# Third layer's attention: the value products in two pieces of 256 queries, one behind each pair of score products

### Which function is being tuned?

```
xn = _layernorm(x, axis=-1)
s = _L2_attn_ref(xn, ...)
g = _silu(_L2_ffn_ref(xn, ...))      # experts, run in the same phase
x = x + s * g

# in _L2_attn_ref
q = q * (1.0 / jnp.sqrt(jnp.float32(hd)))
scores = jnp.einsum('bhqd,bhkd->bhqk', q, k)
attn = jax.nn.softmax(scores, axis=-1)
out = jnp.einsum('bhqk,bhkd->bhqd', attn, v)
```

### What does the change do?

The block before's values come in two pieces, queries 0 to 255 of its half behind the first pair of scores and 256 to 511 behind the second. Their planned places are 0.30 and 0.80 of a block (0.30 for all before). Only the second piece counts up `summed`, and only the first waits for the output copy and the stationary values. The last block of all stays whole; the other layers are as they were.

```diff
         def scores(pe):
-            def values(b):
+            def values(b, side=None):
                 e, kt, q0, q1 = blocks[b]
                 g, hf = batches[e]
-                if b == opens[e]:
+                if b == opens[e] and not side:
                     if e >= 1:
                         pe.wait_ge(S["o_copied"], e)
                     pe.wait_ge(S["v_ready"], g + 1)
                 pe.wait_ge(S["exped"], GH * (b + 1))
-                for a, z in pieces[b]:
+                mid = (q0 + q1) // 2
+                for a, z in pieces[b] if side is None else [((q0, mid), (mid, q1))[side]]:
                     for h in range(GH):
                         last = nc.tensor.matmul(ps_o[32 * h:32 * h + 32, a - hf * HALF:z - hf * HALF], vst[:, g % 2, kt, h, :],
-                                                prob[:, b % PROBS, h, a - q0:z - q0], start=(b == opens[e]), stop=(b == closes[e]))
-                last.then_inc(S["summed"], 1)
+                                                prob[:, b % PROBS, h, a - q0:z - q0], start=(b == opens[e] and not side), stop=(b == closes[e] and side != 0))
+                if side != 0:
+                    last.then_inc(S["summed"], 1)
...
-                    if n == (1 if paired else 3) and b >= 1:
+                    if n % 2 == 1 and b >= 1 and paired:
+                        yield values_at(b - 1) + 0.25 * (n - 1) * lasts[b]
+                        values(b - 1, n // 2)
+                    if n == 3 and b >= 1 and not paired:
                         yield values_at(b - 1)
                         values(b - 1)
```

### Where does the old version spend its time?

One profiled execution on the slowest core, in us unless ns is written; L12 is line 12 of the kernel. 1 busy time (PEld: TensorE's weight loads), 2 busy tenths in 40 slices (PEclk: granted clock), 3 DMA queues, 4 the chain that ended last, 5 costly groups with the idle time before them and its releaser, 6 DMA issues. The chain is left out here.

```text
span 4223.9 us, 77424 instructions
## 1 busy us (share of the span) xinstructions
PE 3664.7 (87%) x28760; PEld 2040.5 (48%) x28760; DVE 2647.4 (63%) x5977; ACT 2149.2 (51%) x4957; POOL 864.8 (20%) x1071
## 2 busy tenths in 40 slices
PE   5988978888989995899898898989888898888987
PEld 3655654444545543333333333345555665555565
DVE  5667646565555654777677777737555665665765
ACT  3555554554555453465565655653554554444454
POOL 1111000000010002122233132124212331431421
PEclk8999988988999898899999999999999999999999
DMA  3212311101101102111011011002120230321212
GB/s 111 61 46 43 75 27 46 40 22 44 24 18 44 29 13 85 35 32 39 18 44 32 24 39 32 23 31 63 36 72 23 61 81 8 80 60 29 56 41 54
DMA packets 149533, 183.37 MB, mean 43 GB/s; under 512 B 34568, under 2 KB 102216, under 8 KB 145832
## 3 DMA queue, kind: packets, MB, share of 16 engines
q1 hardware_dynamic: 143268, 171.01, 15.5%
q10 hardware_dynamic: 5892, 7.41, 0.7%
HBM read 91.69 MB, written 34.08 MB: 30 GB/s over the span
## 5 line engine op out<-in xcount | busy, mean ns | idle before, releaser
L1356 ACT ACTIVATE prob<-ps_st 128x512 f32<-128x512 f32 (+3 forms) x2432 | 1123.5, 510 | 1146.6 <-PE ps_st L1296 577.9
L1389 DVE TENSOR_REDUCE mhalf<-mx 128x1 f32<-128x512 f32 (+3 forms) x2064 | 1256.7, 653 | 589.1 <-PE mx L1330 316.5
L1327 PE MATMUL mx<-ks,qs 56*128 56x512 bf16 (+4 forms) x2304 | 648.7, 365 | 125.9 <-DVE g_tok L1964 52.6
L1267 PE MATMUL ps_st<-qs,ks 59*128 59x512 bf16 (+4 forms) x2432 | 678.1, 350 | 82.5 <-ACT prob L1356 69.9
L1254 PE MATMUL ps_o<-prob,vst 128*32 128x512 f32 (+3 forms) x5376 | 566.7, 504 | 2.7 <-ACT osb L1367 1.5
L1267 PEld LDWEIGHTS ps_st<-qs,ks 75*128 75x128 bf16 (+1 forms) x2432 | 206.3, 98 | 504.9 <-ACT prob L1356 356.0
L1327 PEld LDWEIGHTS mx<-ks,qs 72*128 72x128 bf16 (+1 forms) x2304 | 199.9, 100 | 390.5 <-DVE mhalf L1389 86.4
L1439 POOL COPY vst<-v_tok 128x256 f32<-128x256 f32 x48 | 19.8, 416 | 1137.9 <-PE ps_o L1254 1137.4
L3312 ACT ACTIVATE o<-ps,nm,lrq 128x128 f32<-128x128 f32 x512 | 227.1, 459 | 35.3 <-DVE nm L3427 24.0
L1274 PE MATMUL ps_st<-qx,kx 64*128 64x512 bf16 x1024 | 241.7, 386 | 0.0
L1254 PEld LDWEIGHTS ps_o<-prob,vst 128*32 128x32 f32 x5376 | 113.8, 110 | 165.7 <-issue 65.9
(11 more groups left out here) (488 smaller groups left out, 6563.1 us busy)
## 6 DMA issues: line engine op xcount, KB each, us to landing
qs<-q_scr SPq DMA_DIRECT2D x186, 96.0 KB
ks<-k_scr SPq DMA_DIRECT2D x90, 192.0 KB
lkt<-o SPq DMA_DIRECT2D x256, 64.0 KB, 2.0
lve<-lv SPq DMA_DIRECT2D x24, 512.0 KB, 4.6
lqt<-o SPq DMA_DIRECT2D x160, 64.0 KB, 2.0
tabs<-local_tables SPq DMA_DIRECT2D x4, 2048.0 KB, 8.6
k_scr<-part SPq DMA_DIRECT2D x30, 256.0 KB, 3.2
lqt<-o ACTq DMA_DIRECT2D x96, 64.0 KB, 2.1
```

Source lines behind the costliest of these rows:

```text
L1267: return nc.tensor.matmul(score_bank(GH * b + n)[:, 0:q1 - q0], ks[g % 2][row:row + R + 3, lane, kt * P:(kt + 1) * P], qs[g % 2][row:row + ...
L1327: last = nc.tensor.matmul(bank[:, j * w:(j + 1) * w], qs[g % 2][row:row + R, hf, lane, (t - 4 * hf) * P:(t - 4 * hf + 1) * P], ks[g % 2][r ...
L1356: nc.scalar.activation(prob[:, b % PROBS, h, 0:q1 - q0], ps_st[:, u % 3, 0:q1 - q0], ACT.Exp, scale=scale).then_inc(S["exped"], 1)
L1389: nc.vector.tensor_reduce(mhalf[:, hf, h0:h0 + heads, t - 4 * hf, part], bank[:, 0:heads * (k1 - k0)].rearrange("p (n w) -> p n w", n=head ...
```

### How fast was the old version?

| | |
|---|---|
| median of 3 runs | 4225.28 us (4214.74 to 4245.58) |
| profiled execution: its own time, span | 4225.9 us, 4223.9 us |
| TensorE busy over the span | 3664.7 us (87%) |
| VectorE, ScalarE, GpSimd busy | 63%, 51%, 20% |
| 2100 to 2300 us (third layer): TensorE, VectorE, ScalarE, GpSimd busy | 181.69, 147.90, 116.26, 60.92 us |
| granted TensorE clock there | 0.99 |
| first and last value product of the three attention layers | 75.8 and 2802.5 us |

### What was predicted before the run?

The third layer's attention was taken as bounded by TensorE, busy 181.69 of 200 us. The terms +34 - 37 - 10 + 5, about -8 us on 4225, gave 4217 us, with 4178 to 4264 us holding it 8 times in 10.

### Faster or slower?

Faster: a run takes 0.73% less time than it did.

The changed kernel takes 4199.19 us (median of 5 runs, 4184.60 to 4203.88) against 4229.10 us for the kernel before (5 runs, 4214.74 to 4245.58): a ratio of 0.9927 with a 95% interval of 0.990 to 0.9953, so about 31 us less. The forecast was 4217 us, within 4178 to 4264.

What follows compares the result with a forecast made beforehand.

Steps and rivals of the forecast that it cites:

- Cost of the split: Third layer's value products on TensorE: two 256-column pieces take 1.13 us, 0.13 us more a block, 34 us over 255 blocks.
- Waits for exponentials: Third layer's score products: TensorE idles about 49 us until an exponential frees their bank; 35 to 40 us should go.
- Waits of the maxima products: Third layer's maxima products: 37.2 us idle in 1000 us, mostly waiting for VectorE; more even spacing returns 10 us or so.
- The output copy behind the second piece: Finished output's copy right behind the second piece: a few tenths of a microsecond in 32 batches, at most 8 us; 5 summed.
- The forecast's test of the new order: Values behind each pair of scores make both gaps about 1.0 us, longer than one 0.54 us exponential with its latency.
- The feared other side: TensorE's waits only move to the next late bank or reduction, doubled instructions' fixed cost stays: about 4264 us; no separate chance.

### Why was the prediction right in its range, and what it mis-sized?

The main cause is shown: the change takes away waits of TensorE for the exponential that frees a score bank. The second product of a pair cannot start before 1.29 us after the pair in front of it (170 cases at exactly 1.29 us in the kernel before, none below). The old order had one gap of 0.66 us, with only two maxima products in it, and one of 1.76 us with all value products in it. The new order has about 1.33 us in both. The time by which the second product of a pair starts behind the first fell from 121 to 27 us over the third layer. The attention, from the layer's first score product to its last value products, got 33.2 us shorter (1081.3 to 1048.1), the kernel 31 us (0.9927, interval 0.990 to 0.9953). Three runs tie it to the place: with both pieces behind the first pair the time was that of before (0.9997); with the whole value products behind the second pair as well (1.0013), since the open gap only moved; and with the exponentials cut to half their columns, the old order gained 31.4 us of attention, and the 1.29 us became 1.08 us for an exponential 0.21 us shorter.

Term by term:

- **Cost of the split, forecast 34 us, about 58 us by the rows.** What it priced was right: a piece was to hold TensorE 0.57 us and does, and the value products together hold it 37 us longer (263 to 300). Calling this a fixed cost "of the doubled instructions" was not: sixteen instructions of 256 columns in one stretch took 1.00 us, like eight of 512, so what is paid is a second separate stretch. The forecast also left out what a stretch does to the product before it: maxima products take 0.31 us in front of value products and 0.22 us otherwise. The value products stood in 256 stretches before and in 510 after; 254 more at 0.14 + 0.09 us are about 58 us, an estimate. Here every value product is a tile of 128 rows by 32 columns, and scores and maxima are tiles of 64 rows or fewer by 128 columns. The type of the numbers is not the reason: experts' products, of the same type as the value products but of another tile shape, go from 0.11 to 0.20 us in front of them as well. The Trainium skill, "TensorEngine Tiling (Array Packing)", section "Key Properties", says that changing the tiling mode drains TensorE. By that rule the price goes with the number of changes of mode and not of instructions, and these numbers agree.
- **Waits for exponentials, forecast 35 to 40 us back, measured 94 us.** This is the term that was sized most wrongly. It was read from 43.7 us of idle in 1000 us, about 49 us in the layer, as if counted idle were the wait. With TensorE made to wait for both banks before it issued a pair, the time did not change (1.0003), but idle for exponentials and issue rose to 91.1 us and the score products' busy time fell by 68.0 us. The first product of a stalled pair had run alone inside the wait and hidden much of it. From start to start the wait is whole: 121 us before and 27 us after.
- **The granted clock, not in the forecast, about 8 us lost.** It was at its lower level for 47.5 us of the attention before and for 64.5 us after; half of the difference is 8.5 us, an estimate.
- **Waits of the maxima products, forecast 10 us back.** Nothing came: 37.2 us before and 36.4 us after in the same 1000 us.
- **The output copy behind the second piece, forecast 5 us.** ScalarE waited for the output 12.9 us in 1000 us, but TensorE's idle in front of value products was 1.4 us before and 0.7 us after. It cost nothing that can be seen.

So the forecast of -8 us became -33 us of attention: -94 us of waits, +58 us for the stretches and +8 us for the clock give -28 us, and the last 5 us are not traced to one thing. The direction and the reason of the gain were right. That the time fell into the range is partly luck, since the return and the price were both counted too small and the two errors offset each other by about half. The forecast's test of the new order was lucky too. It held two gaps of about 1.0 us against one exponential of 0.54 us with its latency; by the chain's own measure, start to start, it is 1.33 us against 1.29 us, with 0.04 us to spare. The feared other side, that waits only move, did occur where only the place changed (1.0013), not where the work was divided.

The price of a separate stretch, 0.14 us at its end and 0.09 us at its start, holds up over the whole attention as well. With a third group of value products in each block the attention took 28.7 us more. There 223 stretches were added (in the other 32 blocks two groups ran on as one), at 0.23 us some 51 us; the clock, at its lower level for 40.2 us instead of 64.5 us, gave some 12 us back, and TensorE's idle fell by 8.6 us.

What stays open is the clock. The two kernels with a piece behind each pair (full and short exponentials) had 64.5 and 68.3 us of the attention at its lower level, the five with one stretch a block 44 to 50 us, and the one with three groups 40 us, in one profiled execution each. Whether the order causes this was not tried.

### What carries over to other kernels?

Where one engine feeds another through few buffers, measure the shortest time from one pair to the next that the chain allows (here 1.29 us), and see that the order puts that much work in every gap: 0.66 and 1.76 us waste what 1.33 and 1.33 do not. Here the margin was 0.04 us, so a slightly longer exponential would bring the wait back. Do not take an engine's counted idle for its wait: when only the second of two products is blocked, the first is drawn as busy inside the wait, and the time from start to start shows the whole. When products of another tile shape are divided, count the separate stretches that will really stand in the queue, not the instructions. And compare the granted clock of two profiles before a few microseconds are put down to an order.

### What did the runs show of the hardware that was not expected?

- A pair of score products, one on each half of the rows, holds TensorE 0.22 us (2309.15 to 2309.38), while each is drawn for about 0.38 us. Two maxima products take 0.22 us as well, and 0.31 us when value products follow.
- Doubling the number of value instructions, with their weight loads, cost nothing in one stretch: 1.00 us for 8 as for 16.
- A piece of the value products holds TensorE 0.57 us where the granted clock is 1.00 and 1.01 us where it is 0.50. In the changed kernel, where the granted clock from 1987 to 1992 us is 0.50:

```profile
1989.87 1.08 PE L1255 MATMUL ps_o<-prob,vst 128*32 128x256 f32 x8
1990.88 0.60 PE L1269 MATMUL ps_st<-qs,ks 59*128 59x512 bf16 x2
```

- Code that no kernel changed moved by 28 us: the third layer's first score started between 1711.7 and 1740.1 us in the eight profiles. It goes with the clock: the first of these had 293.5 us at the lower level up to there and the last 352.4 us, 58.9 us more, and half of that is 29 us. The attention of the three kernels with one stretch per block behind the first pair and full exponentials agreed within 1.4 us (1081.3, 1082.3, 1082.7).
- The mean granted clock over the attention was 0.978 before and 0.969 after. The gain is not one of the clock, which worked against it.
